# The first quad of a cross-attention and mixture-of-experts layer: scaled inputs from ScalarE, statistics ahead of the values, TensorE fed while it waits, and earlier band transfers

## The diff under test

In step (-1, 2) ScalarE writes the scaled input of all four kinds from PSUM itself, with scale and bias multiplied beforehand (`fold_scale`, `fold_shift`). VectorE rounds the keys, then the queries, then values and cross queries together. ScalarE makes the high halves of all kinds but the keys. VectorE's low halves of the values and of the cross queries come after the statistics of quad (0, 0). The cross queries of tile 0 are no longer made in steps (0, 0) and (0, 1). TensorE multiplies the identity by itself, 9, 6 and 3 times, ahead of projections 0 and 1 (the transposes between them don't exist in the first step) and of projection 3 of step (0, 0). SyncE issues the 13 transfers of `expert_rows` ahead of the gate's weights and of the residual of tile 1; two waits of TensorE move to where their data is used.

```diff
@@ SyncE
             condition(1)
+            sp.wait_ge(pad_zeroed, 4)
+            for e in range(NE):
+                sp.dma_start(expert_rows[e:e + 1, I * e:I * e + I], ones_row[0:1, :]).then_inc(band_made, 16)
             sp.dma_start(w_gate[:, :, :], gateT.rearrange("(c p) n -> p c n", p=P)).then_inc(s_wg, 16)
...
-            residual(1)
-            sp.wait_ge(pad_zeroed, 4)
-            for e in range(NE):
-                sp.dma_start(expert_rows[e:e + 1, I * e:I * e + I], ones_row[0:1, :]).then_inc(band_made, 16)
             sp.wait_ge(band_made, 16 * NE)
             for q in range(1, 4):
                 sp.dma_start(expert_rows[32 * q:32 * q + 32, :], expert_rows[0:32, :]).then_inc(bands_copied, 16)
+            residual(1)
@@ ScalarE
+                def first_halves(count, s, tys):
+                    act.wait_ge(s, count)
+                    for ty in tys:
+                        for c in range(KC):
+                            last = act.activation(xp[:, ty, 0, c, :], xq[:, ty, c, :], ACT.Copy,
+                                                  scale=in_factor[:, ty, c:c + 1])
+                    last.then_inc(first_high, 1)
...
                 if has(t, j):
                     evac_raw(2)
+                if (t, j) == (0, 0):
+                    first_halves(5, first_others, (TV, TX))
...
-                if has(t + 1) and j == 2:
+                if (t, j) == (-1, 2):
+                    act.wait_ge(z_transposed, 1)
+                    act.wait_ge(fold_made, 2)
+                    for ty in (TK, TQ, TV, TX):
+                        for c in range(KC):
+                            last = act.activation(xs[:, ty, c, :], bank[T_BANK[0]][:, c * P:c * P + P], ACT.Identity,
+                                                  scale=fold_scale[:, ty, c:c + 1], bias=fold_shift[:, ty, c:c + 1])
+                        last.then_inc(first_scaled, 1)
+                    act.wait_ge(first_scaled, 4)
+                    act.sem_inc(zT_ready, 1)
+                    first_halves(5, first_queries, (TQ,))
+
+                if has(t) and has(t + 1) and j == 2:
@@ VectorE
                 dve.tensor_tensor(out_scale[:, :], vec[:, V_PW:V_PW + 1], vec[:, V_PI:V_PI + 1], ALU.mult).then_inc(tab_step, 1)
+
+                dve.wait_ge(tab_step, 1)
+                by_kind = inv_in[:, :].rearrange("p (a c) -> p a c", c=KC)
+                for dst, first in ((fold_scale, V_LNW), (fold_shift, V_LNB)):
+                    dve.tensor_tensor(dst[:, :, :], by_kind, vec[:, first:first + KC].unsqueeze(1).broadcast_to([P, 4, KC]),
+                                      ALU.mult).then_inc(fold_made, 1)
...
+                def first_low(s, count, ty):
+                    dve.wait_ge(s, count)
+                    for c in range(KC):
+                        last = dve.scalar_tensor_tensor(xp[:, ty, 1, c, :], xq[:, ty, c, :], in_factor[:, ty, c:c + 1],
+                                                        xp[:, ty, 0, c, :], ALU.mult, ALU.subtract)
+                    return last
+
                 def first_inputs():
-                    for i, ty in enumerate((TK, TQ, TV)):
-                        scaled_input(ty).then_inc(first_in, 1)
-                        dve.wait_ge(first_in, 8 * i + 1)
-                        for part in quantise(first_in, 0, xs[:, ty].rearrange(flat), xm[:, ty].rearrange(flat),
-                                             xq[:, ty].rearrange(flat), 8, 8 * i + 1, nothing):
-                            part()
-                        for part in split_input(first_in, 0, (ty,), 8 * i):
-                            part()
-                    dve.wait_ge(first_in, 24)
+                    def parts(s, a, b):
+                        kinds = "p a b c -> p (a b c)"
+                        return quantise(s, 0, xs[:, a:b].rearrange(kinds), xm[:, a:b].rearrange(kinds),
+                                        xq[:, a:b].rearrange(kinds), 8, 0, nothing)
+                    dve.wait_ge(first_scaled, 1)
+                    for part in parts(first_in, TK, TK + 1):
+                        part()
+                    dve.wait_ge(first_in, 5)
+                    for c in range(KC):
+                        last = dve.tensor_scalar(xp[:, TK, 0, c, :], xq[:, TK, c, :], in_factor[:, TK, c:c + 1], None,
+                                                 ALU.mult)
+                    last.then_inc(first_in, 1)
+                    first_low(first_in, 6, TK).then_inc(first_in, 1)
+                    dve.wait_ge(first_scaled, 2)
+                    for part in parts(first_queries, TQ, TQ + 1):
+                        part()
+                    dve.wait_ge(first_scaled, 4)
+                    vclip, vbinade, vmagic, vpush, vpull = parts(first_others, TV, TX + 1)
+                    vclip()
+                    vbinade()
+                    first_low(first_high, 1, TQ).then_inc(first_queries, 1)
+                    vmagic()
+                    vpush()
+                    vpull()
+
+                def first_values():
+                    first_low(first_high, 2, TV).then_inc(first_others, 1)
+
+                def first_cross():
+                    first_low(first_high, 2, TX).then_inc(first_others, 1)
+                    dve.wait_ge(first_others, 7)
                     dve.sem_inc(xqkv_step, 8)
+                    dve.sem_inc(xx_step, 8)
...
                 head_stats(2)
+                if (t, j) == (0, 0):
+                    first_values()
+                    first_cross()
...
-                if has(t) and j == 0:
+                if has(t) and t > 0 and j == 0:
                     dve.wait_ge(zT_ready, by(1, t, 1))
                     scaled_input(TX).then_inc(xx_step, 1)
@@ TensorE
+                def keep_busy(times):
+                    for _ in range(times):
+                        nc.tensor.matmul(bank[Y_BANK][:, 0:P], ident[:, :], ident[:, :], start=True, stop=True)
...
                 if (t, j) == (2, 0):
                     pe.wait_ge(s_up, 32)
-                    pe.wait_ge(const_step, 10)
                     pe.wait_ge(pad_zeroed, 4)
-                    pe.wait_ge(bands_copied, 48)
+                if (t, j) == (0, 0):
+                    keep_busy(9)
                 if has(t, j):
                     project(0)
+                if (t, j) == (0, 0):
+                    keep_busy(6)
                 if has(t1, j1):
                     transpose_qk(0)
...
+                if (t, j) == (0, 0):
+                    keep_busy(3)
                 if has(t, j):
                     project(3)
```

More of the change, by code:

```diff
@@ L106, in bass_xattn_moe @@
         inv_in = sb("inv_in", [P, 8])
+        fold_scale = sb("fold_scale", [P, 4, KC])
+        fold_shift = sb("fold_shift", [P, 4, KC])
         inv_smooth = sb("inv_smooth", [P, 32])
@@ L219, in bass_xattn_moe @@
         combs_ready, tanh_done = sem("combs_ready"), sem("tanh_done")
-        first_in = sem("first_in")
+        first_in, first_queries, first_others = sem("first_in"), sem("first_queries"), sem("first_others")
+        fold_made, first_scaled, first_high = sem("fold_made"), sem("first_scaled"), sem("first_high")
         ln1_step, xqkv_step, xx_step = sem("ln1_step"), sem("xqkv_step"), sem("xx_step")
@@ L891, in step @@
                         xq[:, 3].rearrange(flat), 8, 1, nothing)
-                if has(t) and j == 1:
+                if has(t) and t > 0 and j == 1:
                     xhi, xlo = split_input(xx_step, t, (TX,))
@@ L1037, in step @@
                 if has(t + 1) and j == 2:
-                    dve.wait_ge(zT_ready, by(1, t + 1, 1))
+                    if t >= 0:
+                        dve.wait_ge(zT_ready, by(1, t + 1, 1))
                     if t == -1:
@@ L1165, in project @@
                         if j == 0 and t == 0:
-                            pe.wait_ge(first_in, 8)
+                            pe.wait_ge(first_in, 7)
                         elif j == 0:
@@ L1172, in project @@
                         if (t, j) == (0, 0):
-                            pe.wait_ge(first_in, 16)
+                            pe.wait_ge(first_queries, 6)
                         if j == 2:
@@ L1179, in project @@
                     if (t, j, blk) == (0, 0, 3):
-                        pe.wait_ge(first_in, 24)
+                        pe.wait_ge(first_others, 6)
                     dst = bank[P_BANK[blk % 2]][:, :]
@@ L1252, in spread @@
                         pe.wait_ge(combT_ready, by(1, t - 2, 1))
+                        if t == 2:
+                            pe.wait_ge(bands_copied, 48)
                     elif q == 1 and not last_tile(t - 2):
@@ L1347, in step @@
                         pe.wait_ge(condT_ready, by(1, t, 1))
+                    if t == 2:
+                        pe.wait_ge(const_step, 10)
                     nc.tensor.transpose(bank[T_BANK[0]][:, 0:64].bitcast(BF16), comb3[:, :, :].rearrange("p a b -> p (a b)"),
```

## The program it belongs to

```python
def _div_clamp_fp8(x, scale):
    y = jnp.clip(x.astype(jnp.float32) / scale, -FP8_MAX, FP8_MAX)
    y = y.astype(jnp.bfloat16).astype(jnp.float32)
    return _fp8_roundtrip(y)
def _fp8_linear_pertensor(x, wq, w_scale, in_scale):
    xq = _div_clamp_fp8(x, in_scale)
    return jnp.einsum('bsi,oi->bso', xq * in_scale, wq) * w_scale
...
ln_out = _ln(hidden_states, ln_w, ln_b)
q  = _ln(_fp8_linear_pertensor(ln_out, wq,  wq_scale,  q_in_scale), qln_w, qln_b)     # 16 heads of 128
k  = _ln(_fp8_linear_pertensor(ln_out, wk,  wk_scale,  k_in_scale), kln_w, kln_b)     # 8 heads
v  =     _fp8_linear_pertensor(ln_out, wv,  wv_scale,  v_in_scale)
core = _gqa(q, k, v)
qx = _ln(_fp8_linear_pertensor(ln_out, wqx, wqx_scale, qx_in_scale), qxln_w, qxln_b)
kx, vx = jnp.split(cond @ w_kv_x.T, 2, axis=-1)       # no quantising here
xout = _gqa(qx, _ln(kx), vx)
catq = _div_clamp_fp8(jnp.concatenate([core, xout], axis=-1), proj_smooth)
x = x + catq @ wproj.T * (proj_in_scale * proj_w_scale)
# then: layer norm, softmax router over 8 experts, top 2, silu(x@w1)*(x@w3)@w2 for each, and a shared expert
```

## The kernel as it stood

| | us |
|---|---|
| kernel before, 3 runs | 287.57, 287.1, 285.59; median 287.1 |
| time of the profiled execution | 287.86 |
| span of its slowest core (core 3) | 286.0, TensorE's mean granted clock 0.976 |
| core 5 | 285.6, clock 0.976 |
| core 4 | 283.1, clock 0.982 |
| cores 0, 1, 2, 6, 7 | 282.4, 283.1, 281.4, 282.9, 281.1, clock 0.994 each |
| busy on core 3: TensorE / VectorE / ScalarE / GpSimd | 250.6 / 226.1 / 171.6 / 160.5 |

### Its profile

How to read it: one execution, slowest core, us unless ns; L and a number is a source line. 1 busy time by engine, 2 the same in 40 slices (tenths; PEclk the granted TensorE clock), 3 DMA queues, 4 the chain that set the end, 5 groups by cost and what they waited for, 6 DMA issues and landing times.

```text
span 286.0 us, 6292 instructions; the slowest of 8 cores (281.1 to 286.0 us)
## 1 busy us (share of the span) xinstructions
PE 250.6 (88%) x2071; PEld 183.3 (64%) x2071; DVE 226.1 (79%) x738; ACT 171.6 (60%) x406; POOL 160.5 (56%) x333
## 2 busy tenths in 40 slices
PE   2387689879788986999999999999999979999996
PEld 1034364546445563868887667778776759998995
DVE  5876669988989999899787899998766787676441
ACT  2135489577868947495764958695828696521320
POOL 6427689477585937672929264936666361222141
PEclk9995999979999997999999999999999999999999
DMA  5999999970000003000000001000000000000000
GB/s 80 173 186 249 274 329 235 247 133 2 0 2 0 21 4 85 2 1 2 0 3 0 18 3 39 0 2 2 3 0 18 2 18 2 3 1 2 15 5 18
DMA packets 6896, 15.63 MB, mean 55 GB/s; under 512 B 1424, under 2 KB 3568, under 8 KB 6736
## 3 DMA queue, kind: packets, MB, share of 16 engines
q0 software_dynamic: 2304, 5.24, 11.7%
q1 hardware_dynamic: 4560, 9.99, 11.4%
HBM read 19.60 MB, written 0.52 MB: 70 GB/s over the span
## 4 chain that ended last, share of the span: by engine, by line
PE 61%; DVE 19%; ACT 8%; issue 4%; SPq 3%; DMA 3%; POOL 2%; ACTq 0%; DVEq 0%
PE bank L1233 17%; PE bank L1195 9%; PE bank L1245 8%; PE bank L1158 6%; PE bank L1186 6%; PE bank L1314 5%; PE bank L1207 4%; DVE stats L817 3%; PE bank L1358 3%; DVE raw L827 2%; SPq L365 2%; PE bank L1116 2%; ACT raw L688 2%; DVE xp L763 2%; ACT cat L586 2%
## 5 line engine op out<-in xcount | busy, mean ns | idle before, releaser
L1195 PE MATMUL bank<-w_attn,xp 128*128 128x512 f16 x192 | 56.5, 424 | 11.5 <-DVE xp L763 8.4
L1233 PE MATMUL bank<-xnT,w_up 128*128 128x128 f32 x448 | 55.1, 277 | 0.0
L1233 PEld LDWEIGHTS bank<-xnT,w_up 128*128 128x128 f32 x448 | 52.3, 192 | 1.2
L453 POOL TENSOR_TENSOR act_ff<-gu,combs 128x256 f32<-128x256 f32 x28 | 21.1, 757 | 49.5 <-DVE gu L860 37.2
L817 DVE BATCH_NORM_STATS2 stats<-raw 128x6 f32<-128x128 f32 x192 | 41.2, 278 | 6.1 <-ACT raw L556 5.9
L1158 PEld LDWEIGHTS bank<-ident,raw 128*128 128x128 f32 x192 | 24.4, 151 | 25.1 <-DVE raw L827 10.2
L1158 PE MATMUL bank<-ident,raw 128*128 128x128 f32 x192 | 32.4, 295 | 7.9 <-DVE raw L827 4.8
L586 ACT ACTIVATE cat<-bank,inv_smooth 128x128 bf16<-128x128 f32 x128 | 35.7, 384 | 5.3 <-PE bank L1207 5.3
L548 ACT ACTIVATE qkT<-bank,vec,ln_scale 128x512 f32<-128x512 f32 x48 | 38.1, 795 | 0.8 <-PE bank L1158 0.7
L1195 PEld LDWEIGHTS bank<-w_attn,xp 128*128 128x128 f16 x192 | 18.5, 106 | 31.1 <-issue 16.5
L556 ACT ACTIVATE raw<-bank 128x512 f32<-128x512 f32 x48 | 29.2, 609 | 14.1 <-PE bank L1195 11.7
(11 more groups left out here) (129 smaller groups left out, 446.4 us busy)
## 6 DMA issues: line engine op xcount, KB each, us to landing
w_attn<-in_w_blocks POOLq DMA_DIRECT2D x12, 256.0 KB, 11.5
w_kv<-in_kv_blocks SPq DMA_DIRECT2D x4, 512.0 KB, 10.1
w_proj<-in_proj_blocks POOLq DMA_DIRECT2D x4, 512.0 KB, 14.1
w_up<-in_w1T SPq DMA_DIRECT2D x1, 1760.0 KB, 16.3
w_up<-in_w3T SPq DMA_DIRECT2D x1, 1760.0 KB, 24.5
w_down<-in_w SPq DMA_DIRECT2D x1, 1664.0 KB, 28.1
xin<-in_x SPq DMA_DIRECT2D x4, 128.0 KB, 5.4
cin<-in_cond SPq DMA_DIRECT2D x4, 128.0 KB, 4.7
```

The lines of the kernel that those rows point to most:

```text
L1195: last = nc.tensor.matmul(dst, xp[:, ty, part, c, :], w_attn[:, i, c, :], start=(c == 0 and part == 0), stop=(c == KC - 1 and part == 1))
L1233: last = nc.tensor.matmul(dst, w_up[:, w, c, at:at + P], xnT[:, fu % 2, c, :], start=(c == 0), stop=(c == KC - 1))
```

## A guess before measuring

At the start TensorE waits for VectorE's row of input work ahead of the first statistics. Savings of 1.9 + 0.7 + 0.5 + 1.0 = 4.1 us take 287.1 to 283.0 us, range 280.5 to 286.0 us (8 times in 10).

## Measured

Change in run time: -1.5%.

The changed kernel took 282.46 us (median of four runs, 282.19 to 282.99) against 286.38 us for the kernel before on the same chip: a ratio of 0.9853, 95% interval 0.9823 to 0.9884. On a second chip the ratio was 0.9862 (0.9803 to 0.9921). So it is faster by 1.4 to 1.5%, about 4 us. Executions in which the cores of one die ran at a lower clock and took 19 to 35 us longer are left out of every median.

A forecast was written before the change was run, and what follows sets the result against it.

The forecast's parts named there:

- The statistics end 1.9 us sooner: First quad: with input work moved from in front of the statistics, VectorE finishes the inputs about 1.9 us sooner.
- keep the projections from holding the statistics up: Kernel start: behind identity products, projections run at four matmuls in 1.03 us, so the third doesn't delay the statistics.
- The cross queries' halves leave the chain: At 36.35 us and just before: the cross queries' low and high halves leave the chain, saving about 0.7 us.
- The bands: At the 2.56 us wait the bands ended: about 0.5 us comes back, as VectorE's input halves were only just ready.
- Denser work spares half clock: Core 3, 24 to 30 us, clock 0.55 costing about 2.5 us: sooner, denser work spares 1 us of it.
- Weights still streaming: Until about 60 us: weights streaming in could hold up the faster start, leaving 285 us; no separate chance given.
- The other side: Idle gap behind first statistics stays, more half clock: two more such stretches cost 5 us, giving 288 us; no separate chance.

## Review

### Why the prediction was right in its sum and wrong in several of its terms

The main cause of the 3.9 us (286.38 to 282.46 us) is the start: the first quad's statistics are handed to GpSimd at 16.4 us instead of 19.1 us, mean of eight cores, and that lead is kept to the end. Most of the rest is TensorE's half clock, which in the profiled executions struck every core at least once before and two of eight after (the last 3 us of the kernel not counted); between 24 and 30 us it was five of eight before and none after. The forecast was 283.0 us, in a range of 280.5 to 286.0 us.

1. *The statistics end 1.9 us sooner, by what leaves VectorE's row.* Mis-sized: 2.7 us on the mean of the cores. VectorE's row itself (scaling, rounding and splitting of the first inputs) ended 2.5 us sooner on the mean of the cores, at 13.8 instead of 16.4 us; the wider rounding cost 0.45 us where 0.8 us was counted. But the row was only half of it. Without the identity products the changed kernel handed the statistics over at 18.1 us, a gain of 1.0 us, although its row ended at 14.0 us; with them 16.4 us. The same products in the kernel before gained nothing (19.1 us, ratio 1.0015). Once VectorE's row is short, the statistics wait for the projections, and these run at 1.8 us for four matmuls on a TensorE that has idled and at 1.02 us on one that was kept busy. So the products are worth 1.7 us of the 2.7 us, but only together with the shorter row. The prediction said that they keep the projections from holding the statistics up, and had that right.

2. *The cross queries' halves leave the chain, 0.7 us.* This step failed. It was read from the chain of waits of core 3, at 35.7 to 36.7 us, where that core came out of a stretch at half clock. On core 0, which had full clock there, the chain at that point ran through GpSimd's roots and ScalarE's evacuations, and from the second to the third quad's statistics the cores at full clock took 10.2 us before and after; core 3 itself took 10.3 us before. In its place came a cost of 0.3 us: the low halves now run beside GpSimd's small operations, four of which take 0.27 to 0.30 us instead of 0.19 to 0.21 us, on every core. With the halves moved back ahead of the statistics, they took 0.19 to 0.21 us again. The Trainium skill, "SBUF — State Buffer", section "SBUF: two separate sides", says that VectorE operations with two SBUF inputs and GpSimd operations that read SBUF lock one port pair against each other for a whole instruction. The trace agrees in kind: the low halves read `xq` and `xp`, and only the operations beside them are longer, by 0.07 to 0.1 us each.

3. *The bands (the 13 early transfers that fill `expert_rows`) give back 0.5 us.* The wait was sized about right: ahead of the step in which the bands are first needed TensorE waited 1.9 to 2.7 us before, mean 2.4 us, and 1.86 us after; over the quads around it a core at full clock gained 0.3 us. Too small is the term for what the move is worth once the start is faster: putting the 13 transfers back made the changed kernel 284.07 us instead of 282.46 us, and the median core 1.6 to 2.0 us longer (measured on different chips, each against the kernel before). There the wait was 2.4 to 3.9 us, mean 3.1 us, and seven of eight cores had a stretch at half clock there, which cost 1.3 us each. Why that place drops is not settled: it did on five of eight cores in two other variants with the bands early.

4. *Denser work spares half clock, 1 us.* About right in size, wrong in what it was read from. The stretch of core 3 from 22.6 to 29.4 us was priced at 2.5 us; up to the next quad's statistics it cost 0.9 us (10.9 us from the first to the second, against 10.1 us at full clock). Cores 0, 1, 2, 6 and 7 were said to have lost nothing of the kind, as their mean clock of 0.994 suggests; but cores 2 and 7 were at half clock between 23 and 27 us too, for at most 0.3 us, core 6 from 35.1 to 38.5 us, for 1.4 us, and core 1 near 60 us, for 1.7 us. In all core 3's three stretches cost it about 4 us against core 7, the worst of them, near 60 us, 1.8 us. The changed kernel has at most one per core in its profile, and a core with one was 280.2 or 280.9 us long against 278.3 to 279.1 us for those without. Both parts of the change are needed for this. The identity products alone left all eight cores with half clock after an idle stretch of 4.4 us. With the products kept but the halves moved back ahead of the statistics, TensorE idled for 5.4 us and the half clock was back on all eight, at 286.48 us; filling that idle stretch with 26 more products, all else the same, gave a clock of 1.00 on all eight. And the new order without the products left TensorE at the lower level around 21 us on all eight cores (four matmuls in 1.9 us), on five of them because it had not risen yet, for which the granted clock reads 1.00. The Trainium skill, "TensorE: Matmul & The Clock Gate", section "HAM oscillation — how this bites in real kernels", has TensorE fall back to its lower clock when it waits too long between bursts of matmuls. The trace agrees in kind: after 1.2 us of idle time the next matmuls ran at 1.03 us for four on all cores, after 5.4 us at 1.91 us on core 5. But idle time alone does not decide it: in the kernel before, core 3 fell around a wait of 3.1 us, while cores 0, 1 and 6 kept full clock through 3.4 to 3.5 us.

5. *Weights still streaming could hold up the faster start.* Only just: on core 4 of the changed kernel the chain of waits runs through the weights of projection 2, which landed at 13.92 us, but TensorE waited only 0.27 us for them. That a start faster still would be held up by them is likely from this, but no run shows it.

6. *The other side: the identity products end, the idle gap stays, and more cores drop, 288 us.* That is what the products alone did (eight cores instead of five, 287.28 us against 287.26 us before), at less cost than was feared. A drop that was over by 30 us cost 0 to 0.9 us; only the one that ran on, from 24.3 to 34.6 us on core 5 of the kernel before, cost 2.5 us. In the whole change the gap did not stay, because projection 3 moved into it.

The right sum owes something to chance. On the mean core of the profiled executions the gain is 4.0 us, where 4.1 us was forecast for the slowest: 2.7 us from the start (0.8 us more than counted), nothing and then a cost of 0.3 us from the cross queries' halves (1.0 us less), about 0.4 us at full clock in the later quads, the bands' 0.3 us among it (0.5 us counted), and what is left, about 1.2 us, from the half clock (1.0 us counted). Two errors of nearly 1 us cancelled.

### What to carry to other kernels

When one engine's serial row is shortened, look for what it was hiding: here TensorE's lower clock after idle time cost nothing while VectorE was late, and 1.7 us as soon as it wasn't, so that two edits of which one alone gave 0 and the other 1.0 us gave 2.7 us together (counted at the hand-over of the first quad's statistics). Work that isn't urgent (the last projection, its halves) is best placed into the wait of the engine that would otherwise idle; it shortens both the path and the idle stretch that costs the clock. Read the chain of waits on a core at full clock: on the slowest core it may show a step that is critical only because of the stretch at half clock before it. And read the granted clock of each core over time and not its mean over the span: the five cores whose mean was 0.994 each had a stretch at half clock as well.

### What the runs showed of the hardware that was not expected

- The loss of clock and the loss of time are far apart. With the halves ahead of the statistics, filling TensorE's idle stretch raised the clock between 24 and 30 us from 0.50 to 0.78 on the eight cores to 1.00 on all, and gave 0.3 us on the mean core between the first and the second quad's statistics; in other places one stretch of the same or a shorter length cost more: 1.8 us near 60 us, 1.3 us near 105 us.
- The record of the granted clock begins with TensorE's first rise. Where it has no entry yet the windows read 1.00, though four matmuls took 1.87 to 1.91 us, as at a recorded 0.50, and not 1.02 us. At the start of a kernel the level has to be read from the matmuls' durations.
- Cores that do the same work at nearly the same time drop in different places: around the same wait of 1.86 us ahead of step (2, 0) the changed kernel dropped on one core of eight in one profile and two of eight in the other, and the variants without identity products, with the halves first, and with the idle stretch filled on five, one and five of eight. The time is that of the slowest of eight cores, so it pays for the unluckiest.
- GpSimd's operations of 12 elements a partition were stretched by 0.07 to 0.1 us each by a VectorE operation with two SBUF inputs beside them.
